# Last layer: where VectorE sums the chosen gates and finishes their scale

### What is the reference?

```python
logits = x @ router_w.T + expert_bias[None, :]
probs = jax.nn.sigmoid(logits)
top_w, top_idx = jax.lax.top_k(probs, TOP_K)
top_w = top_w / (jnp.sum(top_w, axis=-1, keepdims=True) + 1e-09)
top_w = top_w * ROUTED_SCALE
combine = combine.at[jnp.arange(T)[:, None], top_idx].set(top_w)
h1 = jax.nn.silu(jnp.einsum('th,eih->eti', x, w_gate))
h1w = h1 * combine.T[:, :, None]
routed = jnp.einsum('eti,ehi->th', h1w, w_down)
```

### What was edited?

The eight sums (one row block of 128 each, two per turn) and the three small operations of the scale are issued 60 units later in VectorE's stream. What they compute and the rest of the stream stay as they are. There are 80 units.

```diff
+SUMS_AT = 64
...
                 low1(w)
                 low1(w + 1)
-                if 4 <= w < 4 + NT:
-                    sum_gates(w - 4)
-                    sum_gates(w - 3)
-                if w == 4 + NT:
+                if SUMS_AT <= w < SUMS_AT + NT:
+                    sum_gates(w - SUMS_AT)
+                    sum_gates(w - SUMS_AT + 1)
+                if w == SUMS_AT + NT:
                     finish_scale()
```

### What does the profiler show before the change?

One profiled execution on the slowest core, in us unless ns is written; L12 is line 12 of the kernel. 1 busy time (PEld: TensorE's weight loads), 2 busy tenths in 40 slices (PEclk: granted clock), 3 DMA queues, 4 the chain that ended last, 5 costly groups with the idle time before them and its releaser, 6 DMA issues.

```text
span 459.0 us, 5754 instructions
## 1 busy us (share of the span) xinstructions
PE 407.9 (89%) x1830; PEld 286.1 (62%) x1830; DVE 381.0 (83%) x543; ACT 265.9 (58%) x419; POOL 183.9 (40%) x144
## 2 busy tenths in 40 slices
PE   0389999899488998897998799999999999999995
PEld 0376666676254434664775577777777777777773
DVE  0888999788876765866999999999999999987786
ACT  1135544476367374676664477666676666666762
POOL 3360266642017950283053443455555555400000
PEclk9959999999976599899999999999999999999999
DMA  3510111101100330001011111111111111000001
GB/s 106 197 34 1 35 36 48 47 13 48 49 0 1 93 91 2 0 0 50 0 51 49 49 50 49 50 49 50 49 45 29 31 46 51 4 3 0 6 0 46
DMA packets 11640, 17.87 MB, mean 39 GB/s; under 512 B 3908, under 2 KB 7900, under 8 KB 11612
## 3 DMA queue, kind: packets, MB, share of 16 engines
q1 hardware_dynamic: 11612, 17.53, 12.6%
HBM read 17.00 MB, written 0.52 MB: 38 GB/s over the span
## 4 chain that ended last, share of the span: by engine, by line
PE 69%; DVE 15%; POOL 5%; ACT 4%; issue 4%; DMA 2%; SPq 0%; DVEq 0%; POOLq 0%; ACTq 0%
PE psum L1170 21%; PE psum L1172 18%; PE psum L1171 18%; PE psum L1480 3%; DVE xn L815 2%; PE psum L1393 2%; DMA shifted<-x 2%; PE psum L1362 2%; POOL w_lo L485 1%; DVE nmax L996 1%; POOL w_hi L482 1%; DVE stats L803 1%; PE psum L1334 1%; POOL stacks L531 1%; DVE nmax_pad L1005 1%
## 5 line engine op out<-in xcount | busy, mean ns | idle before, releaser
L1170 PE MATMUL psum<-xT_hi,w_hi 128*128 128x512 f32 x224 | 95.7, 427 | 4.3 <-POOL w_lo L485 2.3
L1171 PE MATMUL psum<-xT_lo,w_hi 128*128 128x512 f32 x224 | 88.9, 397 | 0.0
L1172 PE MATMUL psum<-xT_hi,w_lo 128*128 128x512 f32 x224 | 88.9, 397 | 0.0
L482 POOL TENSOR_TENSOR w_hi<-raw,const 128x512 fp32r<-128x512 f32 (+1 forms) x36 | 37.8, 1049 | 108.8 <-PE psum L1172 107.8
L1170 PEld LDWEIGHTS psum<-xT_hi,w_hi 128*128 128x128 f32 x224 | 42.4, 189 | 27.7 <-issue 12.5
L1130 DVE TENSOR_TENSOR stacks<-hw,stacks 128x1024 fp32r<-128x1024 f32 x40 | 58.8, 1470 | 0.9
L770 ACT ACTIVATE stacks<-hw 128x1024 fp32r<-128x1024 f32 x40 | 42.3, 1058 | 24.9 <-DVE hw L1124 24.9
L485 POOL TENSOR_TENSOR w_lo<-raw,w_hi 128x512 fp32r<-128x512 f32 (+1 forms) x36 | 53.0, 1473 | 2.8
L1172 PEld LDWEIGHTS psum<-xT_hi,w_lo 128*128 128x128 f32 x224 | 42.4, 189 | 10.2
L1171 PEld LDWEIGHTS psum<-xT_lo,w_hi 128*128 128x128 f32 x224 | 42.6, 190 | 7.4 <-issue 0.2
L1170 PE MATMUL psum<-stacks,h_hi 128*128 128x512 f32 x96 | 38.4, 400 | 0.0
(11 more groups left out here) (228 smaller groups left out, 861.5 us busy)
## 6 DMA issues: line engine op xcount, KB each, us to landing
raw<-w_in SPq DMA_DIRECT2D x20, 512.0 KB, 3.6
raw<-w_in SPq DMA_DIRECT2D x8, 384.0 KB, 3.1
par<-split_in SPq DMA_DIRECT2D x1, 801.0 KB, 6.5
sel<-sel_in SPq DMA_DIRECT2D x20, 32.0 KB, 3.3
resid<-x SPq DMA_DIRECT2D x1, 512.0 KB, 5.4
shifted<-x SPq DMA_DIRECT2D x2, 128.0 KB
conv_w_sb<-conv_w SPq DMA_DIRECT2D x1, 256.0 KB, 4.6
out<-resid SPq DMA_DIRECT2D x1, 256.0 KB, 2.3
```

Source lines behind the costliest of these rows:

```text
L482: pool.tensor_tensor(high, full, const[:, ONES:ONES + 1].broadcast_to([P, width]), ALU.mult)\
L1170: mm(dst, wh, rh, start=start, stop=False)
L1171: mm(dst, wh, rl, start=False, stop=False)
L1172: return mm(dst, wl, rh, start=False, stop=stop)
```

### What were the times without the change?

| what | us |
|---|---|
| median of 3 runs (lowest, highest) | 462.07 (461.83, 462.63) |
| the profiled execution, its own time | 460.74 |
| span of its profile | 459.0 |
| TensorE matmul busy, VectorE busy | 407.9, 381.0 |
| ScalarE busy, GpSimd busy | 265.9, 183.9 |

### What was predicted before the run?

VectorE was taken to set the time between 244 and 260 us, TensorE from 260 us on. Closing idle stretches of 1.75 + 2.39 = 4.14 us, with nothing charged late, gave 462.07 - 4.14 = 457.9 us, range 457.0 to 459.9.

### What happened to the run time?

The kernel now needs 0.99% less time.

| | before | after |
|---|---|---|
| median, 17 runs each | 463.22 us | 458.65 us |
| lowest, highest | 460.37, 464.81 | 455.36, 462.56 |
| ratio | | 0.9901, 95% interval 0.9877 to 0.9926 |
| the profiled execution's span | 459.0 us | 456.7 us |
| first gate matmul of the last layer to the last | 211.59 to 446.32: 234.73 us | 213.81 to 443.76: 229.95 us |

The kernel became 1.0% faster, about 4.6 us. The run of 462.56 us is counted as slow (over 1.5% above the fastest of its kernel) and is left out of the ratio.

The account below looks back on a forecast made before the run.

Parts of the forecast that it names:

- An idle stretch of TensorE here is lost for good: TensorE's idle time between 244 and 260 us can't be regained, since all later work is bound by TensorE.
- Both stretches close, 4.14 us: TensorE's idle 1.75 and 2.39 us between 244 and 260 us vanish, as VectorE loses 2.46 and 2.56 us ahead of them.
- The low parts may pick up some of the waiting for GpSimd: VectorE's low parts may inherit part of the removed waiting beside GpSimd's weight splits, but their turn has room; no size given.
- a sum of 160 columns needs far less than 1.41 us: On VectorE beside GpSimd's splits, a sum's 1.41 us was partly waiting; two sums without GpSimd take about half a microsecond.
- The late place is free: Late turns have 1.03 us of VectorE idle each; two sums need about 0.5 us, the scale under one: nothing charged.
- The forecast way to a slower kernel: Low parts take over all GpSimd waiting, idle stretches stay, scale costs 2.56 us late: 462.6 us; chance of slower 0.01.
- two forecasts made in the same way: First to last gate matmul of the last layer: about 232.3 us with only the scale late, 230.0 to 230.4 with three added operations.

### Why was the prediction right?

The forecast was 457.9 us from a before of 462.07, a gain of 4.14 us, in the range 457.0 to 459.9. Measured: a median of 458.65 us, inside that range, and a ratio of 0.9901 (0.9877 to 0.9926), a gain of about 4.6 us. The gain is the fairer comparison: the 462.07 us were the median of three runs, 1.15 us below that of 17 (463.22), and the same sum from 463.22 us gives 459.1.

In what follows the stretch is the time from the first gate matmul of the last layer to the last. A unit is four experts on one half of the rows; turn k is the work on units 2k and 2k+1, from their gate matmuls to the next ones. In it VectorE multiplies silu by gates (its product), ScalarE makes the high part of that, and VectorE the low part, what remains.

**The main cause.** VectorE's eight sums and three scale operations stood, before the change, in turns in which VectorE is nearly full (even without this work it idles only 0.2 us in each turn from 4 to 8), and two pairs of sums and the scale stood beside GpSimd's weight splits. This work held VectorE for 7.33 us there, where its own time is 2.57, and TensorE, whose gate matmuls wait until VectorE has read the gates before them, stood idle for 1.75 and 2.38 us. After the change both idle stretches are gone, and the stretch fell from 234.73 to 229.95 us. With the sums and the scale left out altogether it is 229.95 us too: the change gained all that this work had cost.

- "An idle stretch of TensorE here is lost for good": right for this change. After it TensorE has no idle time over 0.03 us from 222 to 443 us, and the turns outside the disturbed ones agree within 0.02 us in the two profiles, so nothing was given back. It holds only where VectorE is not late again behind the stretch: with the scale alone moved, the turn with the second idle stretch gained 2.47 us and two later turns gave 0.68 us of it back.
- Both stretches close, 4.14 us: right, and a little small. The turns with the idle stretches gave 1.82 and 2.52 us, 4.34 us together, more than the idle time shown. Three turns near them, in which VectorE was still late, gave 0.45 us more; two of them (0.11 and 0.24 us) lie behind 260 us, from where on the forecast saw no loss. The sum counted only the two large stretches, where the measured stage gained 4.78 us.
- The low parts may pick up some of the waiting for GpSimd: right and small. The fourteen low parts of units 4 to 17 took 19.61 us before and 20.24 us after; of the 4.76 us of waiting that the moved work lost (7.33 against 2.57 us), 0.63 us came back there, and TensorE did not wait for it. That a sum of 160 columns needs far less than 1.41 us is right too: without GpSimd it takes 0.32.
- The late place is free: right. A pair of sums takes 0.49 us of 1.03 us of idle time, and the scale takes 0.61 us, not 2.56. With the work left out the stretch is 229.95 us as well, and the time from the last gate matmul to the end of the span is 12.94 us against 12.91 after the change.
- The forecast way to a slower kernel, in which the scale costs 2.56 us late, did not come about: GpSimd's last work ended at 399.7 us and the late sums begin at 407.9. Its mechanism is real, though: with the same work in those middle turns where GpSimd splits weights, the kernel took 467.18 us, 1.0092 of before, and TensorE was idle in five turns.

**Sums and scale apart.** With the sums back in the early place and only the scale late, the kernel took 461.52 us against 462.97 before, and the stretch is 233.00 us: the sums cost 3.05 us there, and moving the scale gains the other 1.73 us. Three operations like the scale, added at unit 12 to the changed kernel, took 2.43 us of VectorE and lengthened TensorE's turns by 1.46 us. A delay of VectorE counts only beyond its lead, the time by which VectorE has read the gates before TensorE asks for the next, so the parts don't add up by their durations (2.46 and 2.56 us stood before the two stretches). The prediction did not need the parts; two forecasts made in the same way, for the scale moved alone and for the three added operations, missed by 0.7 us and by over 1 us.

**What was missing from the picture.** The prediction knew one way by which VectorE's lateness reaches TensorE, the reading of the gates. The runs show two more: a down product that waits for VectorE's low part (0.74 us), and ScalarE, whose silu stands in order behind a high part that waits for VectorE (1.53 us of idle time in a turn, with all the work moved to units 20 to 28). In the later turns, which have one up more, this last way is the first to run out: by an estimate from three profiles TensorE waits when VectorE starts its first product more than about 1.65 us after the gate matmuls, though the gate matmuls come only every 6.10 us.

**Beside GpSimd, or merely early?** Beside GpSimd, as far as the runs show. With the sums in turns 11, 13, 15 and 17 and the scale in turn 19 the kernel took 458.45 us and the stretch is 229.94 us; with the same work one turn earlier each, 467.18 us and 239.02. In these turns GpSimd's splits run from 2.85 us after an even turn's gate matmuls to 3.4 us after the next ones, and the sums stand at the end of VectorE's turn: behind an even turn they meet the splits, behind an odd one they don't. One sum takes 0.32 us in the odd turns and 1.16 to 1.44 us in the even ones. Nothing shows the early turns to be worse in themselves: 2.43 us of added work cost TensorE 1.46 us there, and a pair of sums of 2.45 us cost it 1.81 us in the middle. What the work would cost in early turns away from the splits no run shows; two of the four pairs stood so before the change and took 0.49 us.

The Trainium skill, "SBUF — State Buffer", section "Who interferes with whom", says that a VectorE instruction with two SBUF inputs contends with a GpSimd instruction that reads SBUF, that one in a two-port mode contends with GpSimd too, by a port pair that is held for a whole instruction, and that one with at most one SBUF input, outside those modes, doesn't contend. The traces agree: with all the work in units 20 to 28 two sums ended 0.19 and 0.17 us after GpSimd's operations beside them, and VectorE's product with the gates, one input of which is in PSUM, took 1.21 to 1.22 us in every one of the turns after the change, in 34 of 80 cases beside a GpSimd operation.

### What carries over to other kernels?

Small work that nobody waits for belongs in turns in which its engine idles, and before it is moved, the turns should be looked at one by one: here one turn was the difference between 1% faster and 1% slower. If the engine is VectorE, look at what GpSimd does in the same turn, since a 0.3 us operation can take 1.4 us there. Room before the bottleneck stalls is not the distance to the next wait on the same data: follow each engine that consumes the late result, and what stands behind it in that engine's order.

### What did the runs show of the hardware?

- VectorE beside GpSimd: a sum of 128x160 took 0.32 us alone and 1.15 to 1.44 us beside a split; the scale's first step, on 8 columns, 0.16 us alone and 1.00 to 1.26 us beside; its last step 0.17 us alone and 0.99 to 1.10 beside; the reciprocal between them 0.20 us in both places, though in three of the four profiles GpSimd's next operation began 0.02 us after it did.
- The start of the last layer, with the same code ahead of it, lay between 211.59 and 214.09 us in the eight profiles (before, after and the six experiments). Of the 2.22 us between the profile before and the one after, only about 0.2 are there at 160 us, in the attention stage; the rest arises between there and 168 us. Around that time TensorE's granted clock is at its lower level for a while (0.50 in the third column from the end). Before:
```profile
150.00:160.00 10.00, 9.80 (x34) 5.35 (x31) 8.03 (x14) 3.56 (x6) 9.63 (x7) 0.50 0.30 101
160.00:170.00 10.00, 9.39 (x51) 3.59 (x49) 6.64 (x15) 7.92 (x15) 7.44 (x6) 0.87 0.29 79
```
After:
```profile
150.00:160.00 10.00, 9.78 (x34) 5.20 (x31) 8.07 (x14) 3.57 (x6) 9.58 (x7) 0.50 0.29 99
160.00:170.00 10.00, 9.79 (x38) 3.63 (x36) 6.68 (x15) 5.84 (x11) 6.78 (x6) 0.60 0.33 100
```
  The clock stood at its lower level (0.50, 1.2 GHz) in the first ten microseconds of both and came back earlier in the profile before, at 162.7 us against 168.1. In between the same eight matmuls took 1.28 us there (162.20 to 163.48) and 1.94 us in the other (162.41 to 164.35). In the eight profiles the clock came back between 162.7 and 168.5 us, and the last layer began earliest in the one in which it came back first and latest in the one in which it came back last. This may explain part of the spread of single runs (460.37 to 464.81 us before the change); no run isolated it. The last layer, up to the last gate matmul, has full clock throughout, and its turns that wait for nothing repeat to 0.03 us in the profiles.
